# Attention score products issued bank by bank, the norms' sums merged with their residuals, and 90 instead of 288 unread products

## The chip, the cores and the metric

The kernel runs on one core of a Trainium2 chip. The metric is the device time of one execution in microseconds; smaller is better. Before the change three runs took 877.53, 879.09 and 879.82 us, a median of 879.09.

## The reference

The reference is a decoder of two layers over 32 sequences of 128 tokens with 128 channels, a context of the same shape for the cross attentions, and a mask of the context's tokens. Each sub-layer adds its output to its input and normalises the sum over the channels (six norms, n0 to n5).

```python
# layer 0
x = norm(x + mamba(x))                  # steps m_: projections, conv of 4 taps, silu, decays, gated output   n0
x = norm(x + cross(x, ctx, mask))       # steps c_: one head of 128                                          n1
x = norm(x + choice(x))                 # steps f_: 8 experts that choose 32 tokens each, tanh Gelu          n2
# layer 1
x = norm(x + linear(x))                 # steps l_: 16 heads of 8, features elu + 1, no softmax              n3
x = norm(x + heads(x, ctx))             # steps x_: softmax attention, 16 heads of 8                         n4
x = norm(x + mixture(x))                # steps e_: 6 experts, the two best weighted per token, Gelu         n5
```

In heads, the scores of a head are q k / sqrt(8). The kernel computes them with bf16 products in a form that keeps more digits: q and k are split into three bf16 parts each, and six pairs of parts stand as slots in the contraction, 6 x 8 = 48 rows (KROWS), or 50 (SROWS) with two rows for the shift by the row's maximum.

## The kernel before, in words

The 32 sequences are 8 tiles of 4 (GB = 4, W = 512 columns). Three lanes hold three tiles at a time; tile t uses lane t % 3, so tile 3 can start only when tile 0 is stored. Each lane has two PSUM banks of its own (`bank[g][0]`, `bank[g][1]`); two more are shared by all lanes: `bank_mamba` (index 3; m_xs1 waits for m_skip11 of the tile ahead, L532) and `bank_heads` (index 2; x_max(0) waits for x_sum3 of the tile ahead, L812).

No planner runs in the kernel. Each engine's queue is one list of steps that every tile goes through, and the string TURNS (L118) says digit by digit which tile takes its next step: "pe" for TensorE, "dve" for VectorE, "act" for ScalarE, "pool" for GpSimd, "sp" for the queue that issues the DMAs. `turns` and `run` (L161, L206) expand them. Within an engine the order is fixed, so an instruction that waits holds up all behind it. Steps tell each other by semaphores (`at`, `sig`, `counted`).

The letters "m" and "h" in "pe" are unread products: `filler` (L491) multiplies a constant bf16 matrix of 128 x 512 into `bank_mamba` or `bank_heads`, and nobody reads the result. There are 173 "m" and 115 "h", 288.

The steps that the change touches:

- x_max of TensorE (L805): the scores of one sequence and half of its heads, in 8 passes. A pass has 8 matmuls that alternate between rows 0 to 47 and rows 64 to 111 of the array (j = 0, 1) and fill two banks of three in rotation (`scores_bank`: the lane's two and bank_heads). It signals once. x_max of VectorE (L1327) then takes the maxima of one bank at a time, 16 in a tile; x_nmt, x_shift and stack_shift bring the maxima back as two more rows of q.
- x_weights (L840): the scores again, transposed and with the shift, in 8 such passes into the lane's two banks; x_p of ScalarE (L1580) takes the exponentials of one bank at a time, and x_weights(n) waits for both of the pass before. x_values (L860) multiplies them with the values into bank_heads.
- The residual and the norm: `res`, `c_res`, `f_res` and the last `e_acc` add a sub-layer's output to R in two halves; `norm_stats` (L991) is a step of its own in "dve" and takes the sums of four blocks (L982), their mean and variance (L987) and adds epsilon (L996). GpSimd takes the power -1/2 (L1648), VectorE the shift (L1005), and VectorE, ScalarE and GpSimd write the normalised rows.
- ScalarE's functions are Copy and Identity, Exp, Tanh, Ln, Gelu (e_gelu, L1606) and the tanh Gelu (f_gelu, L1541). Where the next function isn't in the loaded table, the trace shows an ACT_TABLE_LOAD in front of it.
- On "sp": q_to_dram writes the three parts h, m, l of q to memory, stack_q reads them back in the stacked layout; x_max(0) waits for all parts.

The experts of the last sub-layer run as e_up (two per expert, into one bank, but two banks in tile 7), e_gelu, e_down and e_acc.

Of the kernel before, what the change touches and what calls it, by code (L numbers as in the profile page):

```python
# [28 lines left out]
P = 128  # L29
# [82 lines left out]
           "x_a": 2 * GB, "x_amax": 4 * GB, "x_b": 2 * GB, "x_p": 4 * GB, "x_pv": 2 * GB,  # L112
# [7 lines left out]
        "0mmmmmmm000hh0h00hh02hh20hhhhhhhhhhhhhhhhh000hh0000hhh0hh010m0111010hhh01110hh0hh01hhhhhhhhhhh10hh0h01h0"  # L120
        "1111hhhhhhhhhhh0hhhhhh01000110000000010020011212010222121010hhhhhhhhhhhh0101h120hh02102hhhhh220hh021hhhh"
        "hh1hhhh2112h21212010101102100120102010100210001002m00200100100mmmm000110202m21mm10mm010012mmmm100mm01010"
        "00mm0002mm0002010120210101120212m12223123332311233221332211133113311313113121133111312133mm32213121132m3"
        "1321211231313212111mmmmmm3111mm1131231233212313223mm3233243244434223444342322334442224224244322322442222"
        "42324mmmmmm43342324223mm43424233223242424m224m2mm22232243243234423342434m3444354555453345554433454355335"
        "3533535335343355333534355mm54345343345mmm53543433453535434333mmmmmm5333mm3353454354543445354545554656665"
        "64566554466545446664466464644645644654464465546465mmmm546454456mm65445445464646m446m4mm44454465465465645"
        "564656m56665767776755776767565556755775575575775567755557567567mmmm76657565567mmm75765655675756756555mmm"
        "mmm7555mm5575675677656757mm7667776767676677667766mm66mmm76766m6676676766676mm67mm7mmmmmmmmmm6776766mmmmm"
        "mmmmmmmmmm66mm66mm666mmmm7676767m66677676767m67677777mm77mm77mm77677mm77m777mm7mm7mmmmmmmmmmmmmmmm7mm7m7"  # L130
        "77hhhhhhh7hhhhh77777777777777777"
    ),
    "dve": (
        "00200020000020000100001000011011100110011011001000000110011111100021222211021100102201212001210111100212"
        "22221200200000000000002002021112212001100120120101112022102202012111011112011100110331111333133333332233"
        "23333311331312122321331233231222132133333133122322231222112221424222224444442444444433344443224422433233"
        "42443234343423244424442433423334433323332233253353355555553555445554555533553534344543553455435445434355"
        "55535543454454444344433444364644666666466665566566666666544554465456645545666455466466664556645556555645"
        "55445554775557777777757777766767775577575656676577567765766675657777577765676665766666655566666667777777"
        "66766776767766677777767767777777767766667777777777777777"  # L140
    ),
    "act": (
        "00000020020020000001110010111010011100100111010000000001000112201022210212021111022202001211112112121212"
        "00100100010021000001000100201022200010000110100000020002222032322333233231133231122111331132111311311121"
        "11123333121131131213133122121311111313333143433444344342244223423342442222242322432232222234442422432242"
# [3 lines left out]
        "6667676767666666666666667777777777777777777776777777777777777777"  # L149
    ),  # L150
    "pool": (
        "00200020100100111101110001022220222011112011201333333222333123231444442433344243343255455554445535454453"
        "666666556564655645776777766677576765777776676777"
    ),
    "sp": (
# [1636 lines left out]
```

## Time and profile before

| | |
|---|---|
| runs | 877.53, 879.09, 879.82 us; median 879.09 |
| profiled execution | 878.69 us, its span 876.8 us, mean granted clock 0.996 |
| TensorE (PE) | 812.2 us busy, 93% of the span |
| VectorE (DVE) | 600.0 us, 68% |
| ScalarE (ACT) | 458.9 us, 52% |
| GpSimd (POOL) | 283.6 us, 32% |
| DMA | 42.89 MB, mean 49 GB/s |

The span runs from the first to the last instruction of the program. A busy TensorE counts matmuls from their start to a modelled end, so neighbouring matmuls overlap in the rows; the distance from start to start tells what one costs. PEld is TensorE's weight load, one for each matmul. An fp32 matmul shows as two records. Some matmul records can be missing.

### The profile page before, as it was taken

The numbers are of one execution on the slowest core, as the hardware profiler recorded it, in microseconds if no ns is written. First come the engines' busy times: TensorE is split into PE (matmuls) and PEld (weight loads), VectorE is DVE, ScalarE is ACT, GpSimd is POOL, SyncE is SP. The second block draws the span as 40 slices with busy tenths as digits, with TensorE's granted clock in tenths as the row PEclk, the third lists the DMA queues.
The fourth block names the chain that finished last, engine by engine and source line by source line (L and its number), as shares of the span: only waits on it lengthen the run. The fifth ranks groups of instructions, "written<-read, shape, count | busy, mean of one in ns | idle before, by whom it ended". The sixth has DMA issues, their size and how long they took to land.

```text
span 876.8 us, 20920 instructions
## 1 busy us (share of the span) xinstructions
PE 812.2 (93%) x8141; PEld 559.9 (64%) x8186; DVE 600.0 (68%) x2006; ACT 458.9 (52%) x856; POOL 283.6 (32%) x385
## 2 busy tenths in 40 slices
PE   5989989989999999999999999999999999899896
PEld 2447756765776667666776657665776668555545
DVE  4775588567777778687867777677866776275433
ACT  3453643654386554845376555856366553643532
POOL 2443451340435304542054404441055401430010
PEclk9999999999999999999999999999999999999999
DMA  8300023032103020042002120033000220131000
GB/s 312 125 1 14 14 60 85 4 74 77 33 5 95 16 73 3 3 121 73 2 3 86 37 73 3 15 102 80 1 3 27 73 73 3 42 72 48 3 12 13
DMA packets 24030, 42.89 MB, mean 49 GB/s; under 512 B 3182, under 2 KB 17404, under 8 KB 22140
## 3 DMA queue, kind: packets, MB, share of 16 engines
q1 hardware_dynamic: 23932, 41.55, 16.8%
q8 instruction: 65, 1.06, 0.5%
q14 instruction: 33, 0.27, 0.1%
HBM read 26.60 MB, written 14.68 MB: 47 GB/s over the span
## 4 chain that ended last, share of the span: by engine, by line
PE 64%; DVE 16%; ACT 13%; issue 5%; POOL 1%; DMA 0%; DVEq 0%; POOLq 0%; ACTq 0%
PE bank L928 8%; PE bank L943 8%; PE bank L708 6%; PE bank L727 5%; PE bank L509 4%; PE bank L504 3%; PE bank L647 3%; PE bank_heads L871 3%; ACT HF L1606 2%; PE bank L579 2%; DVE st L982 2%; PE bank L855 2%; DVE A L1052 2%; PE bank_mamba L592 2%; PE bank L605 2%
## 5 line engine op out<-in xcount | busy, mean ns | idle before, releaser
L1648 POOL TENSOR_TENSOR sm<-sm,neg_half 128x4 f32<-128x4 f32 x56 | 59.1, 1055 | 401.0 <-DVE sm L996 385.2
L1606 ACT ACTIVATE HF<-bank,w_columns 128x512 f32<-128x512 f32 x90 | 61.7, 685 | 94.7 <-PE bank L928 94.6
L928 PE MATMUL bank<-T,w_we 128*128 128x512 f32 x180 | 97.6, 624 | 10.1 <-ACT HF L1606 10.1
L943 PEld LDWEIGHTS bank<-w_we,HF 128*128 128x128 f32 x720 | 85.5, 192 | 13.0 <-issue 12.0
L943 PE MATMUL bank<-w_we,HF 128*128 128x128 f32 x720 | 89.2, 277 | 0.2 <-DVE R L1413 0.2
L1708 POOL TENSOR_SCALAR HF<-w_shapes,sm 128x128 f32<-128x128 f32 x64 | 50.7, 807 | 83.2 <-DVE sm L1245 83.2
L708 PE MATMUL bank<-A,w_w 128*128 128x128 f32 x480 | 67.9, 284 | 4.0 <-ACT HF L1541 2.7
L1413 DVE SCALAR_TENSOR_TENSOR R<-bank,sm,R 128x128 f32<-128x128 f32 x180 | 50.4, 341 | 29.9 <-PE bank L943 29.9
L975 DVE TENSOR_REDUCE sm<-bank 128x4 f32<-128x512 f32 x96 | 59.8, 641 | 15.2 <-PE bank_heads L825 8.9
L708 PEld LDWEIGHTS bank<-A,w_w 128*128 128x128 f32 x480 | 58.6, 191 | 13.3 <-ACT HF L1541 6.2
L727 PE MATMUL bank<-w_w,HT 128*32 128x128 f32 x1024 | 59.8, 273 | 0.5 <-issue 0.2
L727 PE MATMUL bank<-w_w,HF 128*32 128x128 f32 x1024 | 59.8, 274 | 0.0
L727 PEld LDWEIGHTS bank<-w_w,HT 128*32 128x32 f32 x1024 | 54.5, 110 | 5.0 <-issue 3.3
L727 PEld LDWEIGHTS bank<-w_w,HF 128*32 128x32 f32 x1024 | 54.4, 110 | 0.0
L1475 ACT ACTIVATE X<-R,sm 128x128 f32<-128x128 f32 x48 | 23.6, 492 | 43.4 <-DVE sm L1005 43.2
L1446 ACT ACTIVATE A<-bank 128x512 f32<-128x512 f32 (+1 forms) x40 | 23.9, 598 | 40.1 <-PE bank L504 23.5
L1655 POOL TENSOR_SCALAR X<-R,mv,sm 128x128 f32<-128x128 f32 x48 | 41.6, 867 | 8.5 <-POOL sm L1648 6.8
L928 PEld LDWEIGHTS bank<-T,w_we 128*128 128x128 f32 x180 | 27.2, 190 | 25.6 <-ACT HF L1606 21.8
L1687 POOL TENSOR_SCALAR PT<-w_shapes,sm 128x128 f32<-128x128 f32 x64 | 22.4, 371 | 59.6 <-DVE sm L1116 59.6
L982 DVE BATCH_NORM_STATS2 st<-R 128x6 f32<-128x128 f32 x192 | 41.4, 276 | 0.0
L496 PE MATMUL bank_mamba<-w_shapes 128*128 128x512 bf16 x137 | 39.1, 392 | 1.9 <-issue 0.9
L1585 ACT ACTIVATE PT<-bank 128x512 f32<-128x512 f32 x64 | 35.1, 595 | 7.1 <-PE bank L855 7.1
(247 smaller groups left out, 1875.6 us busy)
## 6 DMA issues: line engine op xcount, KB each, us to landing
KS<-k_parts SPq DMA_DIRECT2D x16, 384.0 KB
w_w<-in_w_w SPq DMA_DIRECT2D x2, 2048.0 KB, 12.4
k_parts<-PT SPq DMA_DIRECT2D x16, 256.0 KB, 2.4
q_parts<-HT SPq DMA_DIRECT2D x8, 384.0 KB, 2.6
QS<-q_parts SPq DMA_DIRECT2D x16, 192.0 KB
A<-in_x SPq DMA_DIRECT2D x8, 256.0 KB, 3.2
CT<-in_ctxT SPq DMA_DIRECT2D x8, 256.0 KB
A<-in_ctx SPq DMA_DIRECT2D x8, 256.0 KB, 3.7
```

The source lines that it names most:

```text
L496: mm(bank[0][k][:], dense[:, 0:P], dense, start=True, stop=True)
L708: last = mm(bank[g][choice_bank(i, g, e)][:, f * P:(f + 1) * P], wt["w1"][:, e, f * P:(f + 1) * P], A[6 + e // 4][g][:, e % 4, :], start=T ...
L727: last = mm(bank[g][1][32 * q:32 * q + 32, b * P:(b + 1) * P], hid, wt["w2"][:, 4 * half + q, f, :], start=(f == 0), stop=(f == FT0 - 1), ...
L928: mm(bank[g][up_bank(i, g, n)][:], wt["we1"][:, e, f * P:(f + 1) * P], flat(T[g]), start=True, stop=True).then_inc(counted["e_up"][g], 1)
L943: last = mm(bank[g][down_bank(i, g, e)][:, b * P:(b + 1) * P], HF[e % 2][g][:, f, b * P:(b + 1) * P], wt["we2"][:, e, f, :], start=(f == 0 ...
L975: return dve.tensor_reduce(out_, in_, AX.X, op, negate=negate)
L982: last = dve.bn_stats(st6[g][:, b, :], src[:, b, :])
L1413: last = dve.scalar_tensor_tensor(R[g][:, b, :], bank[g][down_bank(i, g, e)][:, b * P:(b + 1) * P], sm[6][g][:, b * NE1 + e:b * NE1 + e + ...
L1606: act.activation(HFW[g][:, 2 * (e % 2) + f, :], bank[g][up_bank(i, g, n)][:], ACT.Gelu, bias=col["b1"][:, n:n + 1]).then_inc(counted["e_ac ...
L1648: pool.tensor_tensor(sm[6][g][:, first:first + GB], sm[7][g][:, 0:GB], neg_half[:], ALU.pow)\
L1655: pool.tensor_scalar(X[g][:, GB - 1, :], R[g][:, GB - 1, :], mv[g][:, GB - 1, 0:1], sm[6][g][:, GB - 1:GB], ALU.subtract, ALU.mult)\
L1708: last = pool.tensor_scalar(HFW[g][:, h, b * P:(b + 1) * P], tok_row, sm[0][g][:, n:n + 1], sm[0][g][:, 8 + n:9 + n], ALU.is_equal, ALU.mult)
```

## The change

Three things change, and with them all five strings of TURNS:

- x_max and x_weights of TensorE become 16 passes of four matmuls each, one pass per bank and row half, with a signal for each. x_max(k) waits for the maxima of pass k - 3, x_weights(k) for the exponentials of pass k - 2. VectorE's and ScalarE's steps wait for their own bank's pass. In the list of TensorE's steps x_nmt(0) stands behind x_max(7), and x_nmt(1) behind x_weights(1).
- The residual is no step of its own: `norm_stats` takes it as an argument and runs the first half of the residual, the sums of its two blocks, the second half, and the sums of the other two. "dve" shrinks from 85 steps per tile to 79.
- "pe" holds 43 "m" and 47 "h", 90 unread products. All queues are in another order: tiles 0 and 1 go first, tile 5's and 6's experts stand between the steps of tile 7, and on "sp" q_to_dram("l") stands ahead of stack_q("h").

```diff
 COUNTED = {"m_rd": GB, "m_seg": GB, "m_yb": GB, "m_l": GB, "m_mix": GB, "f_up": NE0, "f_act": NE0, "f_down": 4,
-           "x_a": 2 * GB, "x_amax": 4 * GB, "x_b": 2 * GB, "x_p": 4 * GB, "x_pv": 2 * GB,
+           "x_a": 4 * GB, "x_amax": 4 * GB, "x_b": 4 * GB, "x_p": 4 * GB, "x_pv": 2 * GB,
            "e_up": NE1 * FT1, "e_act": NE1 * FT1, "e_down": NE1, "e_acc": NE1 - 1}
 
...
     "pe": (
-        "0mmmmmmm000hh0h00hh02hh20hhhhhhhhhhhhhhhhh000hh0000hhh0hh010m0111010hhh01110hh0hh01hhhhhhhhhhh10hh0h01h0"
...
-        "77hhhhhhh7hhhhh77777777777777777"
+        "0mmmmmm00001hh10000hhhhhhhhhhhhhhh0hh000000hh0020112100hh01011010hhhhh0111hhhhhh111100011012221112201010"
+        "0022100100001200210021021220hhhhh0021hhhh001201120210101011010122121211210010200121000mmmmmm00011mmmm100"
+        "02100022110010002001000000010000000002000020220mmm211121121112020201122110112111011021211102112111011112"
+        "11111111121110102102mmmmm0120101100021102002100120112121113133313133312311222221133223123333332234344423"
+        "22343244434322232222343432224322244422224222322222322332244232343433342343243223342324322432322332424324"
+        "322342322233324mmmmm424424433343334334435334335454544533344333555333433333334333533553333343433334534535"
+        "4455hhhh3435334545mm3353353535344434435444353344435333444335444354454mmmm4444445444444464446666544445664"
+        "5446546446556546466446565466546565446565654456564644545644656mmmmm65454445646564654665565666767776767775"
+        "556655576677577777567677655765676755576655756756765555mmm55755755755575555555555557666576667756675767666"
+        "77766676667657567756667765666666676667666666776667676567575575656767565566566566767777677767776777677757"
+        "776777777777777777777776777757676655757677565677577777777777777777"
     ),
...
     "act": (
-        "00000020020020000001110010111010011100100111010000000001000112201022210212021111022202001211112112121212"
...
-        "6667676767666666666666667777777777777777777776777777777777777777"
+        "00010000100001000020211011002100111011110010022221111102200100221000010122021022000001110110021101221212"
...
+        "7566566566666657777777777777777777767655677756757777777777776577"
     ),
...
-                load_ctx_rows, k_to_dram, stack_k, q_to_dram("h"), q_to_dram("m"), stack_q("h"), q_to_dram("l"),
+                load_ctx_rows, k_to_dram, stack_k, q_to_dram("h"), q_to_dram("m"), q_to_dram("l"), stack_q("h"),
...
-            def x_max(n):
-
-                b, s = n // 2, n % 2
-
-                def step(i, g):
-                    if n == 0:
+            def x_max(k):
+                b, s, j = k // 4, k % 4 // 2, k % 2
+
+                def step(i, g):
+                    if k == 0:
                         pe.wait_ge(stack_in[number(i, g) % SETS], 128 * (number(i, g) // SETS) + 128)
                         pe.wait_ge(*at(i, g, "x_v_sb"))
                         pe.wait_ge(*at(i, g, "x_q_sb"))
                         if ahead(i, g):
                             pe.wait_ge(*at(*ahead(i, g), "x_sum3"))
                         last_read[2] = at(i, g, "x_sum3")
-                    if n == 5:
+                    if k in (8, 9):
+                        pe.wait_ge(counted["x_amax"][g], nth(i, g, "x_amax", k - 2))
+                    elif k == 10:
                         pe.wait_ge(*at(i, g, "x_nm_l0"))
-                    if n >= 1:
-                        pe.wait_ge(counted["x_amax"][g], nth(i, g, "x_amax", 2 * n - 1 if n == 4 else 2 * n - 2))
+                    elif k >= 3:
+                        pe.wait_ge(counted["x_amax"][g], nth(i, g, "x_amax", k - 3))
                     q_set, k_set = stacks(i, g)
+                    rows = slice(64 * j, 64 * j + KROWS)
                     for m in range(4):
-                        for j in range(2):
-                            rows = slice(64 * j, 64 * j + KROWS)
-                            last = mm(bank[g][scores_bank(2 * n + j)][:, m * P:(m + 1) * P],
-                                      q_set[rows, 4 * s + m, b * P:(b + 1) * P],
-                                      k_set[rows, 4 * s + m, b * P:(b + 1) * P], start=True, stop=True)
+                        last = mm(bank[g][scores_bank(k)][:, m * P:(m + 1) * P], q_set[rows, 4 * s + m, b * P:(b + 1) * P],
+                                  k_set[rows, 4 * s + m, b * P:(b + 1) * P], start=True, stop=True)
...
-            def x_weights(n):
-
-                b, s = n // 2, n % 2
-
-                def step(i, g):
-                    if n % 4 == 0:
-                        pe.wait_ge(shift_in[n // 4][number(i, g) % SETS], 32 * (number(i, g) // SETS) + 32)
-                    if n == 0:
-                        pe.wait_ge(counted["x_amax"][g], nth(i, g, "x_amax", 4 * GB - 2))
+            def x_weights(k):
+                b, s, j = k // 4, k % 4 // 2, k % 2
+
+                def step(i, g):
+                    if k % 8 == 0:
+                        pe.wait_ge(shift_in[k // 8][number(i, g) % SETS], 32 * (number(i, g) // SETS) + 32)
+                    if k < 2:
+                        pe.wait_ge(counted["x_amax"][g], nth(i, g, "x_amax", 4 * GB - 3 + k))
                     else:
-                        pe.wait_ge(counted["x_p"][g], nth(i, g, "x_p", 2 * n - 1))
+                        pe.wait_ge(counted["x_p"][g], nth(i, g, "x_p", k - 2))
                     q_set, k_set = stacks(i, g)
+                    rows = slice(64 * j, 64 * j + SROWS)
                     for m in range(4):
-                        for j in range(2):
-                            rows = slice(64 * j, 64 * j + SROWS)
-                            last = mm(bank[g][j][:, m * P:(m + 1) * P], k_set[rows, 4 * s + m, b * P:(b + 1) * P],
-                                      q_set[rows, 4 * s + m, b * P:(b + 1) * P], start=True, stop=True)
+                        last = mm(bank[g][j][:, m * P:(m + 1) * P], k_set[rows, 4 * s + m, b * P:(b + 1) * P],
+                                  q_set[rows, 4 * s + m, b * P:(b + 1) * P], start=True, stop=True)
...
-                x_max(3), x_nmt(0), x_max(4), x_max(5), x_max(6), x_max(7), x_weights(0), x_nmt(1), x_weights(1), x_values(0), x_weights(2), x_values(1),
-                x_weights(3), x_values(2), x_weights(4), x_values(3), x_weights(5), x_values(4),
-                x_weights(6), x_values(5), x_weights(7), x_values(6), x_values(7),
+                x_max(3), x_max(4), x_max(5), x_max(6), x_max(7), x_nmt(0), x_max(8), x_max(9), x_max(10), x_max(11),
+                x_max(12), x_max(13), x_max(14), x_max(15), x_weights(0), x_weights(1), x_nmt(1),
+                x_weights(2), x_weights(3), x_values(0), x_weights(4), x_weights(5), x_values(1),
+                x_weights(6), x_weights(7), x_values(2), x_weights(8), x_weights(9), x_values(3),
+                x_weights(10), x_weights(11), x_values(4), x_weights(12), x_weights(13), x_values(5),
+                x_weights(14), x_weights(15), x_values(6), x_values(7),
...
-            def norm_stats(n):
-                def step(i, g):
-                    stats_steps(i, g, R[g], f"n{n}", [at(i, g, f"n{n}_res{h}") for h in range(2)])\
-                        .then_inc(sig(f"n{n}_mom", g), 1)
+            def norm_stats(n, residual):
+
+                def step(i, g):
+                    for h in range(2):
+                        residual(i, g, h)
+                        dve.wait_ge(*at(i, g, f"n{n}_res{h}"))
+                        apart(dve)
+                        for b in range(2 * h, 2 * h + 2):
+                            last = dve.bn_stats(st6[g][:, b, :], R[g][:, b, :])
+                    last.then_inc(sig(f"n{n}_stats", g), 1)
+                    dve.wait_ge(*at(i, g, f"n{n}_stats"))
+                    apart(dve)
+                    for b in range(GB):
+                        last = dve.bn_aggr(mv[g][:, b, :], st6[g][:, b, :])
+                    last.then_inc(sig(f"n{n}_mom", g), 1)
...
-            def c_res(i, g):
-                dve.wait_ge(*at(i, g, "c_resid"))
-                dve.wait_ge(*at(i, g, "c_rsum"))
-                for b in range(GB):
-                    if b % 2 == 0:
-                        dve.wait_ge(*at(i, g, f"c_out{b // 2}"))
-                    last = dve.scalar_tensor_tensor(R[g][:, b, :], bank[g][b // 2][:, b * P:(b + 1) * P],
+            def c_res(i, g, h):
+                if h == 0:
+                    dve.wait_ge(*at(i, g, "c_resid"))
+                    dve.wait_ge(*at(i, g, "c_rsum"))
+                dve.wait_ge(*at(i, g, f"c_out{h}"))
+                for b in range(2 * h, 2 * h + 2):
+                    last = dve.scalar_tensor_tensor(R[g][:, b, :], bank[g][h][:, b * P:(b + 1) * P],
                                                     sm[2][g][:, b:b + 1], R[g][:, b, :], ALU.mult, ALU.add)
-                    if b % 2:
-                        last.then_inc(sig(f"n1_res{b // 2}", g), 1)
-
+                last.then_inc(sig(f"n1_res{h}", g), 1)
...
-                res(0, (1, 0), "m_out", "m_twice", 0.5), norm_stats(0), norm_rows(0), c_max, c_rsum, c_pt,
-                c_res, norm_stats(1), norm_rows(1), f_max, f_prob, f_top(0), f_top(1), f_top(2), f_top(3), f_index,
-                f_onehot, f_gathered, f_rows_sb, f_res, norm_stats(2), norm_rows(2), l_kfeat, l_qfeat,
-                l_heads(0), l_heads(1), l_div, res(3, (1, 0), "l_out", "l_resid"), norm_stats(3), norm_rows(3), x_v,
+                norm_stats(0, res(0, (1, 0), "m_out", "m_twice", 0.5)), norm_rows(0), c_max, c_rsum, c_pt,
+                norm_stats(1, c_res), norm_rows(1), f_max, f_prob, f_top(0), f_top(1), f_top(2), f_top(3), f_index,
...
-                    act.wait_ge(counted["x_b"][g], nth(i, g, "x_b", n // 2))
+                    act.wait_ge(counted["x_b"][g], nth(i, g, "x_b", n))
```

`f_res`, the last `e_acc` (now `e_res`) and `res` are cut into halves in the same way as `c_res`.

## Rows read from the trace of the kernel before

**Rows 1.** The three stretches, all engines: stretch, its length, busy us (instructions) by engine, PEclk, DMA.
```profile
0.00:225.00 225.00, 202.06 (x1815) 133.41 (x1828) 152.55 (x511) 105.86 (x207) 81.18 (x120) 0.99 0.25 77
225.00:775.00 550.00, 523.62 (x5663) 373.37 (x5686) 399.72 (x1327) 314.33 (x584) 191.65 (x254) 1.00 0.16 43
775.00:877.00 102.00, 86.51 (x668) 53.12 (x674) 47.69 (x170) 38.66 (x65) 10.73 (x11) 0.98 0.07 22
```

**Rows 2.** The same stretches, unread products alone (L496): PE and PEld busy (records).
```profile
0.00:225.00 225.00, 33.15 (x118) 12.85 (x131) 0.99 0.25 77
225.00:775.00 550.00, 15.37 (x53) 7.29 (x76) 1.00 0.16 43
775.00:877.00 102.00, 18.51 (x72) 7.65 (x81) 0.98 0.07 22
```

**Rows 3.** The middle by 100 us: first and last of five; PE, PEld, DVE, ACT, POOL.
```profile
225.00:325.00 100.00, 95.47 (x991) 67.45 (x994) 75.64 (x254) 58.29 (x108) 35.40 (x47) 1.00 0.17 44
625.00:725.00 100.00, 95.31 (x984) 67.48 (x987) 73.58 (x248) 56.15 (x106) 34.33 (x47) 1.00 0.14 39
```

**Rows 4.** The chain that ended last: shares of the span by engine.
```profile
PE 64%; DVE 16%; ACT 13%; issue 5%; POOL 1%; DMA 0%; DVEq 0%; POOLq 0%; ACTq 0%
```

**Rows 5.** Timeline of TensorE, one pass of x_max: start, us, engine, line, operation, tiles.
```profile
812.08 0.23 PE L825 MATMUL bank_heads<-KS,QS 48*128 48x128 bf16 x1
812.09 0.23 PE L825 MATMUL bank<-KS,QS 48*128 48x128 bf16 x1
812.15 0.22 PE L825 MATMUL bank_heads<-KS,QS 48*128 48x128 bf16 x1
...
812.26 0.21 PE L825 MATMUL bank_heads<-KS,QS 48*128 48x128 bf16 x1
812.27 0.22 PE L825 MATMUL bank<-KS,QS 48*128 48x128 bf16 x1
812.41 1.13 PE L928 MATMUL bank<-T,w_we 128*128 128x512 f32 x2
```

**Rows 6.** Timelines of TensorE and ScalarE, x_weights passes of tile 7; idle before in brackets.
```profile
818.62 0.40 PE L855 MATMUL bank<-QS,KS 50*128 50x128 bf16 x8 [0.60 <-ACT PT L1585]
820.20 0.40 PE L855 MATMUL bank<-QS,KS 50*128 50x128 bf16 x8 [0.58 <-ACT HT L1585]
820.52 0.65 PE L871 MATMUL bank_heads<-HT,A 128*32 128x128 f32 x16
821.78 0.40 PE L855 MATMUL bank<-QS,KS 50*128 50x128 bf16 x8
...
820.64 1.08 ACT L1585 ACTIVATE PT<-bank 128x512 f32<-128x512 f32 x2 [0.49 <-PE bank L855]
```

**Rows 7.** Timeline of TensorE at the end: three holes with unread products.
```profile
784.79 2.97 PE L496 MATMUL bank_mamba<-w_shapes 128*128 128x512 bf16 x13
836.11 3.62 PE L496 MATMUL bank_mamba<-w_shapes 128*128 128x512 bf16 x16
844.58 1.46 PE L496 MATMUL bank_heads<-w_shapes 128*128 128x512 bf16 x6
```

**Rows 8.** The chain that ended last, pieces from 834 us: start, us, what.
```profile
845.39 1.28 ACT L1606
867.33 1.80 PE bank L943 x16
869.13 0.03 issue
```

**Rows 9.** ScalarE's table loads by line: first and last of nine groups, 54 loads.
```profile
L1606 ACT ACT_TABLE_LOAD x14 | 18.0, 1283 | 0.2
L1559 ACT ACT_TABLE_LOAD x1 | 1.3, 1283 | 0.0
```

**Rows 10.** Waits of VectorE: for whom, us in total, times, longest.
```profile
DVE R L1020 <- PE bank L605: 12.3, 9, 8.9
```

**Rows 11.** TensorE around the clock's fall: timeline, then windows (columns as in rows 1).
```profile
118.86 0.55 PE L504 MATMUL bank<-w_shapes,X 128*128 128x128 f32 x3 [1.78 <-DVE X L1008]
...
116.00:118.00 2.00, 0.94 (x5) 0.56 (x5) 2.00 (x8) 0.49 (x1) 1.82 (x3) 1.00 0.22 33
118.00:120.00 2.00, 1.14 (x7) 1.14 (x8) 1.83 (x9) 0.55 (x1) 1.26 (x3) 0.85 0.00 0
120.00:122.00 2.00, 2.00 (x15) 1.18 (x13) 0.89 (x4) 0.17 (x2) 2.00 (x7) 0.50 0.00 0
122.00:124.00 2.00, 2.00 (x9) 1.19 (x9) 1.93 (x7) 0.38 (x2) 2.00 (x7) 0.80 0.00 0
```

More of the change, by code:

```diff
@@ L1012, in res, with residual @@
             def res(n, k, produced, resid, scale=None):
-                def step(i, g):
-                    dve.wait_ge(*at(i, g, resid))
-                    for h in range(2):
-                        dve.wait_ge(*at(i, g, f"{produced}{h}"))
-                        dst, src = R[g][:, 2 * h:2 * h + 2], seqs(bank[g][k[h]][:])[:, 2 * h:2 * h + 2]
-                        if scale:
-                            ins = dve.scalar_tensor_tensor(dst, src, scale, dst, ALU.mult, ALU.add)
-                        else:
-                            ins = dve.tensor_tensor(dst, src, dst, ALU.add)
-                        ins.then_inc(sig(f"n{n}_res{h}", g), 1)
-                return step
+                def residual(i, g, h):
+                    if h == 0:
+                        dve.wait_ge(*at(i, g, resid))
+                    dve.wait_ge(*at(i, g, f"{produced}{h}"))
+                    dst, src = R[g][:, 2 * h:2 * h + 2], seqs(bank[g][k[h]][:])[:, 2 * h:2 * h + 2]
+                    if scale:
+                        ins = dve.scalar_tensor_tensor(dst, src, scale, dst, ALU.mult, ALU.add)
+                    else:
+                        ins = dve.tensor_tensor(dst, src, dst, ALU.add)
+                    ins.then_inc(sig(f"n{n}_res{h}", g), 1)
+                return residual
             def m_stats(i, g):
@@ L1249, in f_gathered, with f_res @@
                 dve.tensor_copy(expert_cols(g, 0), bank_experts(g, 0)).then_inc(sig("f_xi_sb0", g), 1)
[L1251 to L1256 removed]
+            def f_res(i, g, h):
+                if h == 0:
+                    dve.wait_ge(*at(i, g, "f_add_sb"))
+                cols = slice(2 * h * P, (2 * h + 2) * P)
+                dve.tensor_tensor(flat(R[g])[:, cols], flat(X[g])[:, cols], B16[g][:, cols], ALU.add)\
+                   .then_inc(sig(f"n2_res{h}", g), 1)
             def l_kfeat(i, g):
@@ L1328, in step @@
                 def step(i, g):
-                    dve.wait_ge(counted["x_a"][g], nth(i, g, "x_a", n // 2))
+                    dve.wait_ge(counted["x_a"][g], nth(i, g, "x_a", n))
                     b, s, j = n // 4, n % 4 // 2, n % 2
@@ L1403, in e_acc0, with e_add @@
                 dve.tensor_tensor(flat(R[g]), bank[g][1][:], flat(X[g]), ALU.add).then_inc(sig("e_acc0", g), 1)
+            def e_add(i, g, e, b):
+                return dve.scalar_tensor_tensor(
+                    R[g][:, b, :], bank[g][down_bank(i, g, e)][:, b * P:(b + 1) * P],
+                    sm[6][g][:, b * NE1 + e:b * NE1 + e + 1], R[g][:, b, :], ALU.mult, ALU.add)
             def e_acc(e):
@@ L1412, in step, with e_res @@
                     for b in range(GB):
-                        last = dve.scalar_tensor_tensor(
-                            R[g][:, b, :], bank[g][down_bank(i, g, e)][:, b * P:(b + 1) * P],
-                            sm[6][g][:, b * NE1 + e:b * NE1 + e + 1], R[g][:, b, :], ALU.mult, ALU.add)
-                        if e == NE1 - 1 and b % 2:
-                            last.then_inc(sig(f"n5_res{b // 2}", g), 1)
-                    if e < NE1 - 1:
-                        last.then_inc(counted["e_acc"][g], 1)
-                return step
+                        last = e_add(i, g, e, b)
+                    last.then_inc(counted["e_acc"][g], 1)
+                return step
+            def e_res(i, g, h):
+                if h == 0:
+                    dve.wait_ge(counted["e_down"][g], nth(i, g, "e_down", NE1 - 1))
+                    dve.wait_ge(counted["e_acc"][g], nth(i, g, "e_acc", NE1 - 2))
+                for b in range(2 * h, 2 * h + 2):
+                    last = e_add(i, g, NE1 - 1, b)
+                last.then_inc(sig(f"n5_res{h}", g), 1)
             run(dve, "dve", [
```

60 lines of the change are left out of this document (22 added, 38 removed).

## The prediction

> **What bounds the kernel now.** I read the three stretches first: what TensorE does while the first tiles start (0 to 225 us), while tiles follow each other evenly (225 to 775), and at the end [rows 1], then the share of the unread products in them [rows 2]. TensorE is busy for 202.06, 523.62 and 86.51 us, of which 33.15, 15.37 and 18.51 are unread products. The work that counts is therefore 168.9 + 508.3 + 68.0 = 745.2 us, and 131.6 us of the span of 876.8 are waits, filled with an unread product or left empty: 56.1 at the start, 41.7 in the middle, 33.8 at the end. The weight loads of the unread products are all recorded, 131 + 76 + 81 = 288, so one costs 67.03 / 288 = 0.233 us. In the middle TensorE is busy for 95% and VectorE for 75%, ScalarE for under 60 [rows 3]; the chain that ended last runs through TensorE for 64% and through VectorE and ScalarE for 29% [rows 4]. The middle is bound by TensorE's work with some round trips between; start and end are bound by the length of a tile's chain. The time is then work, plus unread products, plus empty waits, and each part of the change is priced in these three.
>
> **Passes by bank: TensorE's work grows.** A pair pass today issues eight matmuls, the two row halves in turn [rows 5]: both halves start together (812.08 and 812.09), the next pair 0.07 later, the last pair at 812.26, and the step behind at 812.41. So a pass takes 0.33 us, of which 0.18 is the row of starts and 0.15 what passes before a step of another shape starts. Four matmuls of one half start at the same distances as four pairs. A bank's pass that stands alone thus costs as much as a pair pass does, 0.33, for half of its work. There are 8 pair passes of each kind in 8 tiles, 128 in all, 128 x 0.33 = 42 us. The new order of "pe", read off against the list of steps, has 256 bank passes in 126 unbroken runs: 27 of one, 71 of two, 26 of three, one of four, one of five. At 0.055 us from start to start (0.18 / 3, less the longer first) and 0.15 behind each run these cost 126 x 0.157 + (1024 - 126) x 0.055 = 69 us if the halves of neighbouring passes never run together, and 62 if the last matmul of one pass and the first of the next do. The work grows by 20 to 27 us; I take 24. These rows are of the interleaved form; no row shows four in a row on one half, so the price could also be nothing, if the hidden half was not what made the pair cheap, or 42, if each half pass costs two.
>
> The Trainium skill (TensorEngine Tiling (Array Packing), Theoretical Speedup and Key Properties) says that row tiles of up to 64 rows run independently, for up to twice the speed. The pair pass shows it: eight matmuls at four distances [rows 5]. By the full factor of two the change would give back all of 42 us; by the rows it gives back 20 to 27, since what follows a run is paid per run, not per matmul.
>
> **What the finer passes free.** In the last tile's second half of the attention, where nothing else is at hand, pair passes follow each other at 818.62, 820.20, 821.78: 1.6 us, of which ScalarE's two exponentials take 1.08 and the pass waits for both [rows 6]. With a wait per bank, ScalarE gets a bank while it works on the other; then 1.2 us remain (the work of TensorE in such a pair: two bank passes in a run, some 0.54, and the product with the values, 0.6). That is 0.4 us in seven places of a tile, 3 us, where the chain binds (last tile), and nothing where other tiles' work stands between.
>
> **Fewer unread products.** 288 become 90: 198 x 0.233 = 46 us less on TensorE. Alone this buys nothing, since they stand in waits; it buys where the wait itself goes. In the new order I counted 67 ahead of tile 3's first step (131 today), 23 from there (76 today) and none from tile 7's l_out on (81 today). I also counted how often two steps of one tile that need another engine's answer between them (c_xt and c_q, f_up and the next f_up, e_up and the next e_up, 22 such kinds) are neighbours in "pe" with no work between: 52 times before, 30 after; e_up to e_up 14 and 5. A round trip of this kind takes about 1 us. So the new order covers waits with work of other tiles, rather than leaving them open.
>
> End: the two largest holes are 13 unread products at 784.79 and 16 at 836.11, with 6 at 844.58 [rows 7]. The second hole, between tile 7's x_out and e_ct, holds in the new order five e_down of tiles 5 and 6, 5 x 1.8 = 9 us at the price of the last one [rows 8], and several e_up; the first holds steps of tile 5. 33.8 us of waits become 17: the 7.7 behind the last matmul (869.13 to 876.8), which stay, and 9 of round trips. Gain 17, with the 3 above in it; 10 to 22 as bounds. Start: 64 unread products fewer are 15 us; some of their places stay as empty waits; I take 12 of 56 (0 to 20). Middle: 53 fewer are 12 us, of 41.7; here fewer neighbours help and a wait that is no longer filled helps nobody; I take 7, between 20 gained and 10 lost.
>
> **ScalarE's table loads.** A load takes 1.283 us and there are 54 [rows 9]. The trace tells which functions share a table: Exp and Tanh one, Ln, Gelu and the tanh Gelu one each, and Tanh needs no load behind the tanh Gelu; by these rules the old order gives 54, the new one 76 to 80. So 22 to 26 loads more, 28 to 33 us of ScalarE, which is idle for over 40% of the middle [rows 3]. Where the load stands between an e_up and its answer it lengthens that round trip, as the last tile's does at 845.39 [rows 8]. The cover is the other tiles' work on TensorE; without it every load would cost 1.28. I take 3 us for these, with the clock below (0 to 15).
>
> **Norm sums, SP, end.** Merging the residual with the norm sums changes no instruction, only their order: two sums stand between the halves of the residual. It fills a wait of VectorE where the second half comes late (the residual of L1020 waited 12.3 us in nine places [rows 10]) and ties the two steps together, so another tile's step can't stand between; 0.5 us either way at a place, hidden by VectorE's 25% idle time, and lost only if VectorE is the one that TensorE waits for. At the very end all of the bank comes at once, so nothing moves. On SP the third part of q goes ahead of the first stack load: the loads that x_max(0) waits for end with the third part anyway. Nothing, or a few tenths in a tile.
>
> **Clock.** The clock fell once in mid-kernel: TensorE was busy for 0.94 and 1.14 us of two stretches of 2 us, with a wait of 1.78 for VectorE, and the granted clock went to 0.50 (1.2 GHz) from 120 to 122 us [rows 11]. 0.15, 0.50 and 0.20 of the three stretches of 2 us were lost, 1.7 us. With fewer unread products this may come a few times more.
>
> **Sum.** 876.8 + 24 (passes) - 17 (end) - 12 (start) - 7 (middle) + 3 (loads and clock) = 867.8. The profiled execution takes 1.9 us more than its span (878.69), so 869.7, 870; it lies 0.4 below the median of 879.09. In other words: work 769, unread products 21, empty waits 78 (64.6 today).
>
> **Rivals.** (1) Slower. The middle is TensorE's, and there the passes grow by 24 / 8 = 3 us a tile while the waits, which come from the norm chains and the gate chains and not from the passes, stay. The place is the middle; the point is a time per tile of 103 us or more against 100 today. With 27 for the passes, 17 for the end, 5 for the start, 5 more waits in the middle and 5 for loads and clock: 876.8 + 27 - 17 - 5 + 5 + 5 = 891.8, some 888 to 894 with the 1.9. For it: TensorE is 95% busy there. Against: fewer neighbours, waits of 42 us to be used. By the Trainium skill's factor of two (TensorEngine Tiling (Array Packing), Theoretical Speedup) the sum would be 870 + 18 = 888, on the same side. Chance 0.24. (2) Even: the end gains its 17, the passes cost 24, the start gives 7: 876.8 + 1.9, 879. Chance 0.16. (3) The clock: unread products are missing where TensorE has little to do, and the clock falls six or more times, 6 x 1.7 = 10 us, of which the start holds most: 880 to 884. For it: it fell even with them. Against: the 15 and 6 that remain stand in the long waits. Chance 0.08. (4) The passes don't lose what I think, because neighbouring passes run side by side: work grows by 10 or less, 855. Chance 0.08.
>
> **How the numbers follow.** Forecast, 862 to 876: 0.44. Rival 4 adds 0.08 below it. A measurement of this kernel tells 0.3% from no change, 2.6 us: below 876.5 is faster, above 881.7 slower. Faster 0.44 + 0.08 = 0.52; same 0.16; slower 0.24 + 0.08 = 0.32. The range has to hold the even case, the clock and the nearer half of rival 1: 855 to 891.
>
> **What would show it.** 90 weight loads of unread products, none behind tile 7's l_out. A run of two passes of 0.5 us between the first start and the next step. Work of TensorE of 765 to 773 us. 76 to 80 table loads. No hole over 3 us between tile 7's x_out and e_ct. The middle at 100 to 102 us a tile; at 103 or more I am wrong by rival 1; a clock under 0.98 as a mean makes rival 3 true.

## The result and the profile after

The changed kernel takes 891.55 us (median of 4 runs, 889.39 to 893.91) against 878.54 of the kernel before: a ratio of 1.0148, interval [1.0129, 1.0166]. It is slower by 13 us; 870 was predicted. The profiled execution takes 889.39 us, its span is 887.6. Of all executions behind the times below one, of e_all at 1527.82 us, fell in a slow state and is left out.

The page after: busy time of the engines, the granted clock in 40 slices, the chain's shares [rows 4].

```profile
PE 799.7 (90%) x7988; PEld 564.2 (64%) x7988; DVE 607.5 (68%) x2006; ACT 488.1 (55%) x878; POOL 283.3 (32%) x385
...
PEclk9997999899999999999999999999999999999999
...
PE 52%; DVE 21%; ACT 11%; DMA 5%; issue 4%; SPq 1%; POOL 1%; DVEq 0%; POOLq 0%; ACTq 0%
```

The three stretches after, as [rows 1], then the unread products alone (line L495), as [rows 2].

```profile
0.00:225.00 225.00, 191.42 (x1857) 133.32 (x1858) 152.29 (x494) 103.62 (x202) 87.12 (x129) 0.95 0.25 74
225.00:775.00 550.00, 506.62 (x5307) 359.90 (x5307) 391.14 (x1287) 328.27 (x584) 179.62 (x240) 0.99 0.16 40
775.00:888.00 113.00, 101.62 (x832) 71.00 (x828) 64.04 (x226) 56.19 (x94) 16.60 (x17) 0.99 0.14 36
```

```profile
0.00:225.00 225.00, 17.69 (x62) 6.32 (x62) 0.95 0.25 74
225.00:775.00 550.00, 7.22 (x28) 2.49 (x28) 0.99 0.16 40
775.00:888.00 113.00, 0.00 (x0) 0.00 (x0) 0.99 0.14 36
```

In the prediction's three sums: work 799.7 - 24.9 = 774.8 us (745.2 before; 769 forecast), unread products 24.9 (67.0; 21), empty waits 887.6 - 799.7 = 87.9 (64.6; 78). All three are too high, the empty waits most. TensorE's share of the chain falls from 64 to 52%, VectorE's rises from 16 to 21%. And the clock column shows what it didn't show before: 0.95 over the first 225 us. Summed over windows of 10 us up to the span's end, one minus the clock times the length, 16.8 us of full speed are lost, against 3.2 before; 1.4 and 1.5 of these lie behind the last product, where TensorE has no more work. (With the last window counted in full it is 17.8 and 4.3, as some expectations have it.) Two of the windows, all engines, and TensorE's wait in the second:

```profile
80.00:90.00 10.00, 9.66 (x54) 8.09 (x54) 6.44 (x10) 2.90 (x11) 0.00 (x0) 0.69 0.01 2
...
350.00:360.00 10.00, 7.00 (x38) 3.28 (x37) 7.84 (x31) 6.73 (x12) 6.30 (x15) 0.66 0.02 4
```

```profile
350.69 0.39 PE L851 MATMUL bank<-QS,KS 50*128 50x128 bf16 x4
354.09 0.60 PE L834 MATMUL bank_heads<-w_shapes,sm 128*16 128x128 f32 x2 [3.00 <-DVE sm L974]
```

The second line waits 3.00 us for VectorE's maxima with nothing to do, and the clock of that window falls to 0.66.

### The profile page after: what moved, and what is told of

It is laid out like the page before. It is cut to its first block, busy times and chain, and to the rows that moved or that the text cites. A ratio compares the mean times of both kernels' runs of the same rounds, so it can differ in the third digit from the quotient of the medians.

```text
span 887.6 us, 20583 instructions
## 1 busy us (share of the span) xinstructions
PE 799.7 (90%) x7988; PEld 564.2 (64%) x7988; DVE 607.5 (68%) x2006; ACT 488.1 (55%) x878; POOL 283.3 (32%) x385
## 3 DMA queue, kind: packets, MB, share of 16 engines
q1 hardware_dynamic: 23932, 41.55, 17.4%
## 4 chain that ended last, share of the span: by engine, by line
PE 52%; DVE 21%; ACT 11%; DMA 5%; issue 4%; SPq 1%; POOL 1%; DVEq 0%; POOLq 0%; ACTq 0%
PE bank L924 6%; PE bank L939 6%; PE bank L726 5%; PE bank L707 5%; DMA QS<-q_parts 4%; PE bank L503 3%; PE bank L508 3%; PE bank L646 3%; DVE sm L974 3%; DVE st L995 3%; PE bank_heads L867 2%; PE bank L851 2%; ACT L1618 1%; DVE R L1410 1%; PE bank L691 1%
## 5 line engine op out<-in xcount | busy, mean ns | idle before, releaser
L1410 DVE SCALAR_TENSOR_TENSOR R<-bank,sm,R 128x128 f32<-128x128 f32 x180 | 50.9, 342 | 32.9 <-PE bank L939 32.6
L995 DVE BATCH_NORM_STATS2 st<-R 128x6 f32<-128x128 f32 x192 | 46.9, 285 | 10.1
L851 PE MATMUL bank<-QS,KS 50*128 50x128 bf16 x512 | 39.1, 221 | 2.2 <-ACT PT L1597 0.8
```

What stands on the lines that cost most here:

```text
L851: last = mm(bank[g][j][:, m * P:(m + 1) * P], k_set[rows, 4 * s + m, b * P:(b + 1) * P], q_set[rows, 4 * s + m, b * P:(b + 1) * P], start= ...
L995: last = dve.bn_stats(st6[g][:, b, :], R[g][:, b, :])
L1410: return dve.scalar_tensor_tensor(R[g][:, b, :], bank[g][down_bank(i, g, e)][:, b * P:(b + 1) * P], sm[6][g][:, b * NE1 + e:b * NE1 + e + ...
```

## The experiments

Each ratio is to the kernel before, run on the same chip, with its 95% interval. "Old order" is the kernel before, "new order" the changed kernel. The fences give each edit shortened, and in words where it is long.

### e_bank: the bank passes alone, in the old order

```
 "pe": every x_max / x_weights digit twice, e.g. ...33... -> ...3333...
-            for m in range(4):
-                for j in range(2): last = mm(bank[g][scores_bank(2 * n + j)] ...)
+            for m in range(4): last = mm(bank[g][scores_bank(k)] ...)      # j = k % 2
-"x_a": 2 * GB, "x_b": 2 * GB
+"x_a": 4 * GB, "x_b": 4 * GB
```

> The kernel before with only its score passes made bank-wise: each of its 128 two-bank passes is replaced, where it stands, by two half-row passes of one bank, each with its own wait and its own signal. All orders, the unread products, the norm sums and SP's order stay. Theory P (the bank passes lie on TensorE's path, as the prediction's +24 us had it): a two-bank pass took 0.33 us and two one-bank passes 0.50 us, so 128 x 0.17 = +22 us of TensorE's work, and with most of it on the path the time is 890 to 901 us. Theory F (the passes are mostly paid by waits that end sooner, since DVE and ACT are called after half a pass): 878 to 885 us. Theory O (the loss of the changed kernel lies in its order or its clock, not in the passes): as F.

Measured: 877.91 us, ratio 0.9987 [0.9977, 0.9996]. The passes cost nothing here; theory P falls. The timeline of TensorE in e_bank shows why, at two passes that the program issues as four products and then four:

```profile
813.35 0.23 PE L826 MATMUL bank_heads<-KS,QS 48*128 48x128 bf16 x1
813.36 0.23 PE L826 MATMUL bank<-KS,QS 48*128 48x128 bf16 x1
813.41 0.22 PE L826 MATMUL bank_heads<-KS,QS 48*128 48x128 bf16 x1
813.43 0.22 PE L826 MATMUL bank<-KS,QS 48*128 48x128 bf16 x1
...
813.54 0.22 PE L826 MATMUL bank<-KS,QS 48*128 48x128 bf16 x1
813.68 0.70 PE L926 MATMUL bank<-T,w_we 128*128 128x512 f32 x1
```

The second pass does not queue behind the first: its products start 0.01 us behind the first's, in turn, as in a pair pass [rows 5]. From first start to next step it is 0.33 us again; over the 121 of 128 places where the two stand together the median is 0.337 us, and 0.327 for a pair pass, where I had 0.50 for two bank passes.

The Trainium skill (TensorE: Matmul & The Clock Gate, Part 3: Packing small matmuls, The mechanism) says of tiles on different row groups that they overlap, which this shows, and of matmuls that they start in program order, "strict FIFO, no reordering", which it contradicts: product 1 of the second pass starts ahead of product 2 of the first.

### e_norm, e_norm2, e_step: the norm sums alone, in the old order

```
 "dve": residual and norm_stats are one step, at the residual's place (e_norm, e_step) or at the sums' (e_norm2)
+    for h in range(2):
+        residual(i, g, h)
+    for h in range(2):                      # e_step only; e_norm, e_norm2: one loop, as in the changed kernel
         dve.wait_ge(*at(i, g, f"n{n}_res{h}"))
         ... bn_stats of the half's two blocks
```

> The kernel before with only the norm sums merged: each residual addition and the sums behind it become one step of DVE, half by half, at the place where the addition stood; nothing else moves. The prediction's term was 0. Theory P, F and O alike: within 2 us of the kernel before, 877 to 881 us. Rival: the sums are called earlier than other tiles' work that stood between (in 10 of 48 places), which delays that work: 881 to 884 us.

> The kernel before with merged norm sums, half by half, the merged step now at the place where the sums stood (in e_norm, 902.4 us, it stood where the addition stood; in 38 of 48 cases the two are next to each other). Theory M (the step's own length costs): 886 to 895 us. Rival D (in e_norm other tiles' rows were pushed behind the merged step, at 10 places): 878 to 882 us here.

> The kernel before with addition and sums as one step at the place of the addition, as e_norm, but inside it both halves are added before the sums, as in the kernel before. What is left of e_norm is then the 10 places where other tiles' work between addition and sums is now behind the sums. Theory M: 880 to 888 us. Rival D: 896 to 903 us, as e_norm.

Measured: e_norm 902.36 us, 1.0256 [1.0238, 1.0273]; e_norm2 904.00, 1.0289 [1.0272, 1.0306]; e_step 887.64, 1.0114 [1.0094, 1.0134]. All expectations for e_norm fell, its rival's 884 too; e_norm2 lies beyond theory M's 895, e_step within its range. The place hardly matters (e_norm, e_norm2). What does is the alternation inside the step: 1.4% of 878.5, 12 us, between e_norm and e_step. The other 10 us (e_step against before) are the step as one piece, which puts other tiles' work behind it in 10 places; no run takes these 10 us apart further. The clock is not the cause: it is 0.992 to 0.993 in e_norm and 0.993 to 0.996 in e_step. TensorE's waits for normalised rows, before, in e_norm and in e_step (for whom: us, times, longest):

```profile
PE bank L504 <- DVE X L1008: 2.7, 4, 1.8
```

```profile
PE bank L504 <- DVE X L1016: 15.7, 13, 2.0
```

```profile
PE bank L504 <- DVE X L1017: 7.8, 8, 1.8
```

Since e_norm and e_step issue the same TensorE instructions in the same order, each can be laid beside its twin: the lag grows to 17.9 us in the two profiled executions (more than the 12, since e_step's is the fastest of its four), in some 25 steps of 0.3 to 0.5 and a few larger ones; the twelve at the transposes of normalised rows hold 8.4 of it, with the largest, 2.21. The chain from the first residual addition to the end of the variance step, with all its inputs there, takes 2.62 us instead of 2.23, or 2.98 instead of 2.59: 0.39 more. Laid side by side, 37 of the 48 chains are longer by 0.34 us or more, and all 48 together by 14.9 us; in the others the step waits for an input, which takes up most of the difference.

### a_split: the alternation undone in the new order

```
     for h in range(2):
         residual(i, g, h)
+    for h in range(2):
         dve.wait_ge(*at(i, g, f"n{n}_res{h}"))
```

> The changed kernel with one thing undone inside its merged step: both halves of the residual are added first, and the sums of the four sequences follow, as in the kernel before; the step stays one step, and every order stays. Theory M (adding and summing half by half makes DVE wait for each half's addition before its sums: in the kernel before with merged sums, a chain from the first addition to the end of the moments took 2.60 to 2.66 us where both halves lay ready, against 2.21 to 2.36 us, and 48 such chains stand ahead of TensorE's transposes): up to 48 x 0.35 = 17 us, about half of it on the path, so 880 to 886 us. Rival D (the merge costs by what it displaces in DVE's order, not by its own length): 890 to 893 us.

Measured: 882.63 us, 1.0039 [1.0020, 1.0058], so 9 us of the 13 come back with one line. It isn't the clock that brings them back: its ten runs show 0.972 to 0.983, the changed kernel's four 0.972 to 0.981. The timelines of VectorE, the third-last norm chain in the changed kernel and in a_split:

```profile
860.68 0.60 DVE L1410 SCALAR_TENSOR_TENSOR R<-bank,sm,R 128x128 f32<-128x128 f32 x2
861.38 0.49 DVE L995 BATCH_NORM_STATS2 st<-R 128x6 f32<-128x128 f32 x2
861.78 0.59 DVE L1410 SCALAR_TENSOR_TENSOR R<-bank,sm,R 128x128 f32<-128x128 f32 x2
862.48 0.49 DVE L995 BATCH_NORM_STATS2 st<-R 128x6 f32<-128x128 f32 x2
863.07 0.38 DVE L1000 BATCH_NORM_AGGREGATE mv<-st 128x2 f32<-128x6 f32 x4
863.48 0.17 DVE L1003 TENSOR_SCALAR sm<-mv 128x4 f32<-128x4 f32 x1
```

```profile
857.82 1.12 DVE L1411 SCALAR_TENSOR_TENSOR R<-bank,sm,R 128x128 f32<-128x128 f32 x4
858.86 0.86 DVE L996 BATCH_NORM_STATS2 st<-R 128x6 f32<-128x128 f32 x4
859.82 0.38 DVE L1001 BATCH_NORM_AGGREGATE mv<-st 128x2 f32<-128x6 f32 x4
860.23 0.17 DVE L1004 TENSOR_SCALAR sm<-mv 128x4 f32<-128x4 f32 x1
```

Instructions that don't need each other overlap (four additions of 0.34 in 1.12, the sums start before the last addition's end). A sum that waits for an addition just issued starts 0.10 us behind its end. In halves this happens twice, and the overlap is lost: the variance step starts 2.80 us behind the first addition instead of 2.41.

The Trainium skill (VectorE: DVE Perf Modes, The DRAIN you can't avoid) says of eight copies in a row that a semaphore behind each costs nothing extra. In this chain a wait for the instruction just issued does cost: what follows without a wait starts before the end, what follows with one 0.10 us behind it.

### a_fill, e_tail, e_few: the unread products

```
 a_fill  "pe": 123 m / h put in where TensorE stood empty for 0.4 us or longer, e.g.
-"0mmmmmm00001hh10000hhh ..."
+"0mmmmmm000hh01hhhh10000hhh ..."
 e_tail  "pe" of before: the last 79 m / h taken out
 e_few   "pe" of before: 94 of 288 m / h kept, the groups of six and more ahead of tile 6's mixture
```

> The changed kernel with 123 more unread products, put into the places where TensorE stood empty for 0.4 us or longer in its profile (47 of 58 such places; in the others both spare banks are in use), so 213 in all and order otherwise unchanged. Theory C (the fall of the granted clock between 70 and 360 us, 17.8 us by the windows against 4.3 us before, is the missing products' price): mean clock back to 0.99, time 880 to 884 us. Theory P (passes): the clock comes back only in part or is not on the path, 888 to 895 us, and the products that now stand ahead of waiting steps may cost some of it.

> The kernel before without the 79 unread products from the last two tiles' mixtures on (its last 102 us); everything else stays. The prediction gave the end -17 us (10 to 22), from products that stand ahead of ready steps and from tile 7's order together. Theory T (the products alone hold the end up): 862 to 872 us. Rival W (they lie in waits that are there anyway, or what they hold up waits for DVE or POOL next; the order made the changed kernel's end shorter): 876 to 880 us. Rival C (the granted clock falls without them): 880 to 890 us.

> The kernel before with 94 of its 288 unread products: the groups of six and more ahead of tile 6's mixture stay (the first tiles' big ones among them), all others go; every order stays. Theory C (their number in the middle and at the end keeps the clock up): clock below 0.985 and 882 to 892 us. Rival W (the big early groups are what the clock needs): clock 0.99 and 868 to 880 us.

Measured: a_fill 884.15 us, 1.0055 [1.0039, 1.0071]; e_tail 885.88, 1.0089 [1.0072, 1.0106]; e_few 890.49, 1.0135 [1.0118, 1.0152]. Theory C holds in all three (a_fill a little above its range); theories T and W fall. In the old order the removal alone makes the kernel as slow as the whole change. The last stretch of e_tail beside [rows 1]:

```profile
775.00:884.00 109.00, 78.93 (x589) 51.03 (x587) 46.13 (x161) 38.24 (x64) 10.73 (x11) 0.85 0.07 20
```

Some 18 us of products are gone (79 x 0.233), and the stretch got longer, at a clock of 0.85 instead of 0.98: by the windows 15.5 us of full speed lost in it, 1.5 before. In e_few this stretch stands at 0.85 too. In a_fill the clock of the first 225 us is 1.00 instead of 0.95:

```profile
0.00:225.00 225.00, 201.74 (x1965) 136.45 (x1981) 160.63 (x513) 110.34 (x210) 87.15 (x129) 1.00 0.25 74
```

By the windows 10.6 us are still lost in its span (16.8 in the changed kernel's), mostly between 320 and 360 us, where two tiles use both spare banks and no product could be put.

### a_split_fill, a_best: both undone

a_split's line with a_fill's products; a_best has 27 more of these, chosen in the same way.

> The changed kernel with both: the residual's halves ahead of the sums (as in a_split) and the 123 unread products in TensorE's empty places (as in a_fill, which took 884.2 us). Theory M with the clock: the two gains add, 873 to 879 us. Rival D: 883 to 886 us, as a_fill alone.

> a_split_fill (875.9 us) with 27 more unread products, in the places of 0.35 us and longer at which TensorE stood empty in that kernel's own profile and a spare bank was free. Theory C: the remaining fall of the clock (12 us by the windows, 2.6 us of it behind the last product) is mostly between 310 and 360 us, where both spare banks are in use, so little is left to gain: 873 to 876 us. Rival: the products hold back steps that are ready, 876 to 880 us.

Measured: a_split_fill 875.86 us, 0.9966 [0.9953, 0.9978]; a_best 875.90, 0.9969 [0.9955, 0.9983], so the 27 products more change nothing. The two gains nearly add (1.09% and 0.93% alone, 1.82% together). This version beats both kernels, the one before by 0.3%. The page of a_split_fill shows TensorE as busy as before the change, 93%, with 213 unread products among it:

```profile
PE 814.6 (93%) x8076; PEld 569.6 (65%) x8111; DVE 602.1 (69%) x2006; ACT 487.5 (56%) x878; POOL 283.7 (32%) x385
```

### a_pair: neighbouring passes issued in turn

```
+    in words: if the next turn is a pass of the same kind and tile, wait for both, then
+        for m in range(4): send1(m); send2(m)
```

> The changed kernel in its own order, where every two bank passes of one tile that follow each other directly (101 pairs; 54 passes stay single) are issued with their products alternating between the two halves of the array's rows, after the waits of both; both signals stay. Theory P (passes on the path): 101 x 0.17 = 17 us less work of TensorE, time 874 to 882 us. Theory O with the clock (the products that were taken away let TensorE's granted clock fall, which costs 10 us or more): the pairs make waits longer and gain little, 886 to 892 us. If both waits ahead of a pair cost what its alternation saves: 889 to 894 us.

Measured: 903.33 us, 1.0248 [1.0206, 1.0290], 12 us slower than the changed kernel, outside all expectations. By e_bank the products alternate without this, so nothing was to be gained; the first pass now waits for what the second needs, and the windows lose 32.0 us of full speed instead of 16.8. The profiled executions, 906.80 and 889.39 us, differ by 17.4, so most of it can be the clock; that the longer waits let it fall is argued, not shown. The run tells nothing of the price of the passes.

### a_tab: fewer table loads

```
-ACT.Gelu_apprx_tanh ... ACT.Gelu
+ACT.Tanh ... ACT.Tanh
```

> The changed kernel with Tanh in place of both Gelu functions, so that its outputs differ: by the count of the changed kernel's table changes (76) the loads of ACT's tables fall to some 16. Its time is read only for the price of 60 loads of 1.28 us. Theory H (the loads lie in ACT's idle time, as 55 per cent busy would allow): 888 to 892 us. Rival L (each load ahead of an e_gelu, f_gelu or x_p that TensorE waits for is on the path; the +22 loads of the change are then +5 us or more): 860 to 880 us.

Measured: 890.85 us, 1.0136 [1.0105, 1.0168], the same as the changed kernel (its outputs differ, so it is read for the time alone). Table loads there, first and last of 13 groups (76 in all), and in a_tab (17):

```profile
L1618 ACT ACT_TABLE_LOAD x21 | 26.9, 1283 | 0.8 <-PE bank L939 0.4
...
L1542 ACT ACT_TABLE_LOAD x1 | 1.3, 1283 | 0.0
```

```profile
L1513 ACT ACT_TABLE_LOAD x8 | 10.3, 1283 | 0.1
...
L1518 ACT ACT_TABLE_LOAD x7 | 9.0, 1283 | 0.1
...
L1480 ACT ACT_TABLE_LOAD x1 | 1.3, 1283 | 7.4 <-POOL sm L1660 7.4
...
L1618 ACT ACT_TABLE_LOAD x1 | 1.3, 1283 | 0.9 <-PE bank L939 0.9
```

59 loads fewer, 76 us of ScalarE, bring no time. Rival L falls. That the loads are hidden whole isn't shown: the clock of a_tab's runs is 0.967 to 0.979, the changed kernel's 0.972 to 0.981, on average 4 us more of full speed lost, and this may have taken back a gain of that size.

### e_all: the three parts in the old order

The edits of e_bank, e_norm and e_few together.

> The kernel before in its own order with all three parts of the change in it: bank-wise passes (as e_bank, -1 us), merged norm sums half by half at the place of the addition (as e_norm, +23 us) and 94 unread products (as e_few, +12 us). Theory S (the parts add, and the new order makes up for most of them): 905 to 918 us, so the order of the changed kernel, 891.6 us, is worth 14 to 26 us. Rival N (the new order is worth nothing; the products that go make room for the longer sums): 886 to 897 us.

Measured: 917.58 us, 1.0434 [1.0413, 1.0455]. Theory S holds, at the upper end of its range: the parts cost 38 us in the old order (33 as the sum of the three alone), the changed kernel is 13 above, so its order, with the places of its products, is worth 25. Part of this is the clock: 0.960 to 0.966 in e_all, 0.972 to 0.981 in the changed kernel. With the clock up and the sums not alternating, the new order (a_split_fill) is 1.35%, some 12 us, ahead of the old one (e_step, with e_bank's -1); this is an estimate from three runs, which differ in their unread products too.

## Why the prediction was wrong

**The step that failed** is the one on the norm sums, put at 0: "Merging the residual with the norm sums changes no instruction, only their order", with 0.5 us either way at a place, "hidden by VectorE's 25% idle time, and lost only if VectorE is the one that TensorE waits for". At a norm it often is that one: TensorE's transposes stand at the chain's end and waited for it 13 times in e_norm, and idle time elsewhere hides none of that. Nor does it go either way: 37 of the 48 chains got longer by 0.34 us or more. It measures 9 us in the new order (a_split). The row I leaned on, 12.3 us of waits in nine places [rows 10], gave the merge a gain that it has only where the second half comes late; most of its waits are now gone anyway (2.4 us after), while both halves mostly come together.

**The second** is "Alone this buys nothing, since they stand in waits", said of the unread products, with 3 us for loads and clock. The products hold up the clock; without them the wait stays and what follows runs slower. 13.6 us more of full speed are lost, and a_fill gets back 8 (0.93%). Undoing both steps brings back 16 us (a_split_fill) of the 22 between forecast and measurement. This is rival 3, which had the mechanism and its place (the start) and a chance of 0.08; the mean clock came out at 0.981 in the profiled execution and at 0.972 to 0.977 in the three others, below the 0.98 that I had set for it. It fell in seven windows of 10 us in mid-kernel, not in one stretch. That "the 15 and 6 that remain stand in the long waits" was an argument against it that the trace doesn't bear out.

**The passes** were +24, by 0.50 us for a run of two. In the old order they cost nothing (e_bank). That TensorE's work grew by nearly the forecast size is luck. Its busy time in the two kinds of passes, before, in e_bank and after:

```profile
0.00:877.00 877.00, 25.43 (x512) 14.45 (x512) 1.00 0.17 49
...
0.00:877.00 877.00, 25.44 (x512) 14.48 (x512) 1.00 0.17 49
```

```profile
0.00:878.00 878.00, 27.58 (x512) 15.89 (x512) 1.00 0.18 49
...
0.00:878.00 878.00, 28.31 (x512) 16.74 (x512) 1.00 0.18 49
```

```profile
0.00:888.00 888.00, 31.88 (x512) 20.14 (x512) 0.98 0.18 48
...
0.00:888.00 888.00, 39.08 (x512) 23.24 (x512) 0.98 0.18 48
```

50.9, 55.9 and 71.0 us, 20 more. Neighbours that start one behind the other are nearly free, as rival 4 said. But in the new order 55 passes stand alone in time, with another step or 0.25 us between them and the next pass, and each is busy for 0.39 us, as a whole pair was before (50.9 / 128 = 0.40). The prediction counted 27 single ones and had their price right; the rest are neighbours that a wait parts. What these 20 us cost there was not isolated.

**The order**, -36 for end, start and middle, measures -25 (e_all to the changed kernel), part of which is the clock. How the 25 divide between the three wasn't measured. The end came as described: no hole over 3 us between tile 7's x_out and e_ct, where 16 unread products stood [rows 7], and e_down and e_up of other tiles follow each other:

```profile
839.63 1.05 PE L646 MATMUL bank<-w_wo,A 128*128 128x128 f32 x8
840.52 1.95 PE L939 MATMUL bank<-w_we,HF 128*128 128x128 f32 x16
842.31 1.88 PE L924 MATMUL bank<-T,w_we 128*128 128x512 f32 x4
844.02 1.95 PE L939 MATMUL bank<-w_we,HF 128*128 128x128 f32 x16
845.81 0.60 PE L503 MATMUL bank<-w_shapes,X 128*128 128x128 f32 x4
```

The last 113 us have 11.4 of waits, 8.5 of them behind the last product. **The rest**: 90 unread products, 62, 28 and 0 by stretch, against 67, 23 and 0; 76 table loads, as counted, at no price that a_tab shows. **Rival 1** has the number (892) and its point (103.0 and 103.9 us from the start of tile 5 to 6 and 6 to 7), but not the reason: with the same passes a_split_fill is faster than before. The point was no good sign either: the new order starts tiles 3 and 4 only 36.1 us apart, and from tile 3 to 7 the mean distance is 92.4 us, against 99.8 before.

## What to carry to other kernels

An engine that is idle for a quarter of the time still sets the pace where it is the last link of a chain: count how often a chain is run through (48 times) and multiply, before calling 0.4 us nothing. On VectorE, put independent instructions ahead of the one that waits; a wait on the instruction just issued gives up the overlap, 0.39 us for the two of a chain here. Filling a wait of TensorE with work that nobody reads is not waste while it holds the clock: take out a product only where real work takes its place, as at this kernel's end, and look at the granted clock by windows, not at its mean.

## What the hardware showed beside this

Two runs of products on different row halves, issued one after the other, run alternately (0.337 us for both, 0.324 for one alone in front of other work). So a finer split of such a pass is nearly free as long as the two stay neighbours and neither waits.
